# Thirteen weight tiles split inside pass A, new order tables, and a last stage with eight buffer pairs

## The chip, the cores and the metric

One core of a Trainium2 chip. The metric is device time in microseconds of one execution; lower is better. The kernel before takes 4441.65 us (median of three runs, 4437.75 to 4444.85).

## The reference, cut to what matters

Input x is 32 sequences of 512 tokens with 256 channels, float32. Four residual layers follow each other:

```python
x = x + attn_a(layernorm(x))   # latent = x @ Wc_down; 16 query heads of 16, ONE shared key/value head; causal softmax; @ Wc_proj
x = x + ffn(layernorm(x))      # a recurrence over the 32 sequences, see below
x = x + attn_b(layernorm(x))   # 16 heads of 16 with keys and values of their own; causal softmax; @ Wo.T
x = x + ffn(layernorm(x))      # the same weights, the state starts again

def ffn(x):                    # x[t]: one sequence, 512 rows of 256
    c = in_c (the same row for all 512)
    for t in range(32):
        f, i = sigmoid(x[t] @ wf.T + c @ uf.T + bf), sigmoid(x[t] @ wi.T + c @ ui.T + bi)
        g = tanh(x[t] @ wc.T + c @ uc.T + bc)
        c = f * c + i * g
    return tanh(x @ wo.T + c @ uo.T + bo)     # the FINAL state goes into all 32 sequences
```

So the output of an ffn layer can be finished only when all 32 sequences have gone through the recurrence: tanh needs the term of the last state, called the bias here.

## The kernel before, in words

**Stages.** At the start 15 weight tiles of 128 x 512 are loaded and split into a high and a low part (`wh`, `wl`; a product is three matmuls high-high, high-low, low-high), and the first state is made (`first_state`). Pass A does attention A, its residual, and the recurrence of the first ffn, and writes x and the product x @ wo.T (called h) to memory. After it the final state times uo plus bo becomes `c_bias`. Pass B reads both, adds tanh(h + bias) to x, and does attention B and the second recurrence in the same way. The last stage reads x and h of the 32 sequences again and writes x + tanh(h + bias).

**Steps and tables.** A pass goes in steps b = -2 to 32; steps 2 to 29 are one loop body. The work on a sequence is spread over up to four steps (`OFF`: an item with offset 2 works two sequences ahead of the step, one with -1 a sequence behind). A step has 44 units (`UA`): four groups of four heads, eleven score tiles each. For unit u, TensorE (PE) does `e`u, the scores for the exponentials, then the items of its table at u; `x` in its table is the next score tile for the row maxima. ScalarE (ACT) does the exponential of u and then its items, GpSimd (POOL) the causal mask of u and its items, VectorE (DVE) the row maximum of unit (u + 22) modulo 44 and its items, and the DMA queue of SyncE (SP) its items. Each engine goes strictly through its list, so an item that waits holds up all behind it on that engine.

**Items.** `xT` transposes the normalised input, `lat q kv k` and `v` are projections, each split into three parts: `q0` on ACT is the first part, on DVE the rest, `q0+` the second part on ACT and the third on POOL. SP's `wq0` writes the parts to memory and `st0` to `st3` read them back stacked for one group of heads. `m0` to `m3` transpose the row maxima, `d0` to `d3` on SP put them as two rows under the queries, which the exponentials of that group wait for. `p`g.q are the products with the values, `y` and `yT` bring their result back, `o0 o1` are the output projection, `po` the residual and its normalisation, `sT a g c s` the gates and the new state, `h0 h1` the product with wo. `hload b t r x2st` are pass B's reading of h, adding the bias, tanh, sum and store. `lx` and `lxr` are the normalisation of the next input; `load` fetches it.

**Banks.** Results of `BANKED` items go by turns to two work banks of PSUM (`ps_w`); PE claims a bank when the use before last is freed. Row maxima have two banks (`MAX_BANKS`), exponentials three, probabilities eight buffers.

**What the change touches.** SP's weight loads (L359 to L363), DVE's splits (L729 to L738) and `first_state` (L742) ahead of the passes, PE's wait for all weights (L926); both tables (L93 to L130); the bias product `by_token` (L953), whose rows come out with token p of block b on partition p; and the last stage. That reads whole rows, four tokens next to each other on a partition (`rows`), so c_bias goes through memory once to change its layout (L461 to L464). Four buffer pairs (`x_c`, `h_c`, L322, L323) hold x and h of a sequence. DVE adds the bias to h (L920), ACT takes tanh (L724), POOL adds x (L588), SP stores. In SP's loop (`store_c`, L466) each store is followed by the load of the next h for that pair, then by a wait for this store, then by the load of the next x:

```python
sp.wait_ge(sum_c, XC * t + (i + 1))
sp.dma_start(out_c[XC * t + i], x_c[i][:, :, :]).then_inc(out_stored[i], 16)
if not last:
    sp.dma_start(h_c[i], h_rows[XC * t + (XC + i)]).then_inc(c_loaded[i], 16)
    sp.wait_ge(out_stored[i], 16 * t + 16)
    sp.dma_start(x_c[i][:, :, :], x3_c[XC * t + (XC + i)]).then_inc(c_loaded[i], 16)
```

Of the kernel before, what the change touches and what calls it, by code (L numbers as in the profile page):

```python
# [80 lines left out]
for _items, _off in (("lx0 lx1 lx2 lxr lx3 lx4 xT0 xT1 load hload b0 b1 t0 t1 r0 r1 x2st", 2),  # L81
# [154 lines left out]
def build(nc, x, wts, cols, bo_rows, out):  # L236
    ctx = ExitStack()
    with ctx:
# [10 lines left out]
        bias_dram = nc.dram_tensor("bias_dram", (1, T, C), F32, kind="Internal").ap()  # L249
# [65 lines left out]
        bias_stored, bias_loaded = sem("bias_stored"), sem("bias_loaded")  # L315
# [6 lines left out]
        x_c = (x_in, x_res, xn, tok)  # L322
        h_c = (x_new[:, :, :],) + tuple(gate[:, g, :, :].rearrange("p k (a c) -> p (k a) c", c=C) for g in range(3))  # L323
# [33 lines left out]
        def _(sp):  # L357
            sp.dma_start(col[:, :], cols).then_inc(small_loaded, 16)
            for i in range(NW):  # L359

                if i >= 6:
                    sp.wait_ge(w_low, i - 5)
                sp.dma_start(gate[:, (i % 6) // 2, i % 2, :], wts[i]).then_inc(w_raw[i % 6], 16)  # L363
# [93 lines left out]
            x3_c, h_rows, out_c = rows(x3_dram), rows(hb_dram), rows(out)
            for i in range(XC):
                sp.dma_start(x_c[i][:, :, :], x3_c[i]).then_inc(c_loaded[i], 16)
                sp.dma_start(h_c[i], h_rows[i]).then_inc(c_loaded[i], 16)  # L460
# [28 lines left out]
        def _(pool):  # L489
# [644 lines left out]
```

## Time and profile before

| | us |
|---|---|
| median of three runs | 4441.65 |
| the profiled execution, its own time | 4442.3 |
| its span, first to last instruction | 4440.6 |
| PE busy | 4104.4 (92%) |
| DVE busy | 3427.9 (77%) |
| ACT busy | 2531.7 (57%) |
| POOL busy | 1769.6 (40%) |
| mean DMA rate | 105 GB/s |

The shares are averages over stages that differ. The page's 40 slices of 111 us each show PE at 9 tenths except in the first, about the 20th, and the last two, in which DMA is at 5 and 8 tenths. So the profile has to be read stage by stage.

### The profile page before, as it was taken

To read this page: it belongs to the slowest core of one execution; us is meant where nothing else is said; L and a number is where in the kernel's file an instruction comes from. 1 tells how busy PE (TensorE), PEld (TensorE's weight loads), DVE (VectorE), ACT (ScalarE), POOL (GpSimd) and SP (SyncE) were. 2 spreads that over 40 slices of the span, in tenths; PEclk is the share of its full clock that TensorE was granted. 3 is DMA by queue.
4 is the path that set the end of the run, shared out by engine and by line. 5 is a ranking of instruction groups with operands and counts; after the bars stand their busy time and mean duration, and the time that the engine had idled before them with its cause. 6 is when DMAs were issued, how large, how long until landed. Compare 5 with 4: busy or idle time off the path is not lost.

```text
span 4440.6 us, 112726 instructions
## 1 busy us (share of the span) xinstructions
PE 4104.4 (92%) x29072; PEld 2675.6 (60%) x29072; DVE 3427.9 (77%) x11788; ACT 2531.7 (57%) x5027; POOL 1769.6 (40%) x3727
## 2 busy tenths in 40 slices
PE   4999999999999999996899999999999999999920
PEld 2566666666666666665466666666666666666520
DVE  6888888888888888873787888887788788888522
ACT  2666666666566656652466666566566566656511
POOL 2333333333333333332444444444444444444224
PEclk8999999999999999998899999999999999999965
DMA  3222222222222222321544444444444444444258
GB/s 90 81 81 74 79 87 84 79 76 79 81 84 84 76 80 76 89 68 51 136 118 123 120 127 112 123 126 114 126 123 115 122 120 124 114 122 117 59 199 279
DMA packets 358523, 468.12 MB, mean 105 GB/s; under 512 B 54304, under 2 KB 307232, under 8 KB 358432
## 3 DMA queue, kind: packets, MB, share of 16 engines
q1 hardware_dynamic: 358432, 467.07, 36.2%
q8 instruction: 38, 0.62, 0.1%
q14 instruction: 53, 0.43, 0.0%
HBM read 286.53 MB, written 178.26 MB: 105 GB/s over the span
## 4 chain that ended last, share of the span: by engine, by line
PE 86%; issue 6%; ACT 2%; DVE 2%; POOL 2%; DMA 1%; SPq 0%; ACTq 0%; POOLq 0%; DVEq 0%
PE ps_w L934 40%; PE ps_y L1025 14%; PE ps_max L998 12%; PE ps_exp L1010 12%; PE ps_w L950 6%; ACT probs L655 1%; PE ps_w L1050 1%; DVE rest L808 0%; DVE ps_max L790 0%; ACT parts L616 0%; ACT y_raw L660 0%; POOL x_in L588 0%; POOL xn L588 0%; PE ps_w L983 0%; ACT xT_h L605 0%
## 5 line engine op out<-in xcount | busy, mean ns | idle before, releaser
L790 DVE CUSTOM_DVE_ANT_0 ps_max<-ps_max,neg_mask 128x512 f32<-128x512 f32 (+3 forms) x4096 | 1930.1, 513 | 521.4 <-PE ps_max L998 513.3
L514 POOL TENSOR_SCALAR_AFFINE_SELECT probs<-probs 128x128 f32<-128x128 f32 (+2 forms) x2816 | 1004.8, 364 | 2177.3 <-ACT probs L655 2153.8
L655 ACT ACTIVATE probs<-ps_exp 128x512 f32<-128x512 f32 (+1 forms) x2816 | 1457.7, 558 | 404.7 <-PE ps_exp L1010 293.1
L998 PE MATMUL ps_max<-ks,qs 96*128 96x512 bf16 (+3 forms) x4096 | 973.7, 305 | 38.3 <-DVE row_max L790 22.2
L1010 PE MATMUL ps_exp<-qs,ks 98*128 98x512 bf16 (+3 forms) x4096 | 941.9, 302 | 8.5 <-ACT probs L655 5.2
L1025 PE MATMUL ps_y<-probs,v_sb 128*32 128x512 f32 (+3 forms) x8192 | 701.7, 443 | 10.3 <-POOL probs L514 10.1
L998 PEld LDWEIGHTS ps_max<-ks,qs 96*128 96x128 bf16 x4096 | 348.3, 98 | 440.5 <-DVE row_max L790 199.3
L1010 PEld LDWEIGHTS ps_exp<-qs,ks 98*128 98x128 bf16 x4096 | 349.4, 98 | 383.1 <-ACT probs L655 143.5
L790 DVE DVE_READ_ACCUMULATOR2_ANT row_max<- 128x1 f32 x4096 | 578.5, 141 | 0.0
L667 ACT ACTIVATE gate<-ps_w,col 128x512 f32<-128x512 f32 x384 | 263.8, 687 | 549.7 <-PE ps_w L934 549.7
L1025 PEld LDWEIGHTS ps_y<-probs,v_sb 128*32 128x32 f32 x8192 | 195.0, 109 | 293.6 <-issue 172.6
L522 POOL TENSOR_TENSOR parts<-rest,parts 128x512 bf16<-128x512 f32 x224 | 265.8, 1187 | 230.6 <-ACT parts L622 230.6
L934 PE MATMUL ps_w<-c_h,wh 128*128 128x512 f32 x768 | 351.9, 458 | 0.0
L934 PE MATMUL ps_w<-tT_h,wh 128*128 128x512 f32 x768 | 337.7, 440 | 3.3 <-DVE tT_l L778 3.0
L934 PE MATMUL ps_w<-wh,tT_h 128*128 128x256 f32 x1024 | 304.7, 298 | 3.2 <-DVE tT_l L778 3.2
L934 PE MATMUL ps_w<-c_l,wh 128*128 128x512 f32 x768 | 304.7, 397 | 0.0
L934 PE MATMUL ps_w<-tT_l,wh 128*128 128x512 f32 x768 | 304.6, 397 | 0.0
L934 PE MATMUL ps_w<-tT_h,wl 128*128 128x512 f32 x768 | 303.5, 395 | 0.0
L934 PE MATMUL ps_w<-c_h,wl 128*128 128x512 f32 x768 | 303.1, 395 | 0.0
L934 PE MATMUL ps_w<-wl,tT_h 128*128 128x256 f32 x1024 | 286.0, 279 | 0.0
L934 PE MATMUL ps_w<-wh,tT_l 128*128 128x256 f32 x1024 | 285.8, 279 | 0.0
L808 DVE SCALAR_TENSOR_TENSOR rest<-ps_w,parts 128x512 f32<-128x512 f32 x224 | 154.2, 689 | 72.1 <-ACT parts L616 72.1
(104 smaller groups left out, 6483.3 us busy)
## 6 DMA issues: line engine op xcount, KB each, us to landing
scratch<-parts SPq DMA_DIRECT2D x576, 128.0 KB
qs<-scratch SPq DMA_DIRECT2D x256, 192.0 KB, 3.0
qs<-scratch SPq DMA_DIRECT2D x256, 128.0 KB, 3.0
x_dram<-x_new SPq DMA_DIRECT2D x64, 512.0 KB, 3.7
ks<-scratch SPq DMA_DIRECT2D x128, 192.0 KB, 3.4
x_in<-x_dram SPq DMA_DIRECT2D x40, 512.0 KB, 4.7
x_res<-x_dram SPq DMA_DIRECT2D x40, 512.0 KB, 4.2
x_in<-x SPq DMA_DIRECT2D x32, 512.0 KB, 3.8
```

The costliest lines, as they stand in the source:

```text
L514: pool.affine_select(out=pr, in_=pr, compare_op=ALU.is_ge, fill=0.0, base=0, pattern=[[0, k], [1, P]], channel_multiplier=-1).then_inc(S[" ...
L522: pool.tensor_tensor(part[:, 2 if unit % 2 == 0 else 0, :], rest[:, at % 2, :], part[:, 1, :], ALU.subtract).then_inc(S["part3"], 1)
L655: act.activation(probs[:, P_AT[u], 0:used], ps_exp[:, E_AT[u], 0:used], ACT.Exp)\
L667: act.activation(gate[:, g, m, :], ps_w[:, w.slot(use), :], ACT.Tanh, bias=col[:, 2 * g + m:2 * g + m + 1], scale=0.5 if g < 2 else 1.0)\
L790: ins = dve.tensor_tensor_reduce(out=bank, in0=bank, in1=neg_mask[:, T - width:T], scale=1.0, scalar=LOWEST, op0=ALU.add, op1=ALU.max, acc ...
L808: dve.scalar_tensor_tensor(out=rest[:, at % 2, :], in0=ps_w[:, w.slot(use), :], scalar=SCALE if unit % 2 == 0 else 1.0, in1=parts[:, at % ...
L934: ins = pe.matmul(dst, a, b, start=first and i == 0, stop=last and i == n - 1)
L950: ins = pe.transpose(bank[:, b * P:(b + 1) * P], src[:, b, k * P:(k + 1) * P], ident[:, :])
L998: ins = pe.matmul(bank, qs[0:ROWS, 4 * g + j, qb * P:(qb + 1) * P], ks[0:ROWS, 4 * g if ph.shared else 4 * g + j, 0:width], start=True, st ...
L1010: ins = pe.matmul(ps_exp[:, E_AT[u], i * width:(i + 1) * width], ks[0:ROWS + 2, 4 * g if ph.shared else 4 * g + j, kb * P:(kb + 1) * P], q ...
L1025: ins = pe.matmul(ps_y[32 * j:32 * j + 32, T - width:T], v_sb[:, kb, g, v:v + 32], probs[:, P_AT[g * NU + unit], i * width:(i + 1) * width ...
L1050: filled(pe.transpose(claim(w, use)[0:4 * TB, 0:P], row_max[:, g, :, :].rearrange("p h b -> p (h b)"), ident[:, :]), w, use)
```

## The change

It has three parts. (1) x is loaded first, then two weight tiles (those of the latent and the query, and of key and value); DVE splits these two during the first normalisation, and the other thirteen in pass A's step 0, three units apart (after units 5, 8, ... 41). Six of these are loaded at the end of step -1, seven in step 0, each when a raw buffer is free. The first state is made at the end of step 0. PE waits for two weights at step -1 and for all at step 1. (2) Pass A's PE table moves three items by a unit, and pass B's five tables are new. (3) The last stage has eight pairs, in buffers of pass B that are free at its end: x in `ks` and `qs`, h in `probs`, `x_in`, `xn`, `h_in`, `v_next`. SP fills all eight after pass B's own list, each kind when its buffer is free; the next x follows a store of two tiles earlier (`C_LAG`). The bias product takes every fourth token (a strided read of the state), so its rows are in the right layout at once.

```diff
@@ TABLES["A"]["PE"], the three places
-  3: "x", 4: "y3", 5: "q0 x", ...   24: "x", 25: "x g3 a4 x x", ...   39: "x x p3.0", 40: "x", ...
+  4: "x", 5: "y3 q0 x", ...   24: "x g3", 25: "x a4 x x", ...   39: "x x p3.0 x", ...
@@ TABLES["B"]
-        "PE": {0: "q0 x", 1: "p3.2 p3.3 x m1", 2: "x", 3: "y3 x k0", 4: "x", 5: "yT0 x", 6: "yT1",
-               7: "x p0.0 x o0 o1 x x v0 q1", 8: "x x v1 k1 x", 9: "p0.1", 10: "x sT0 sT1", 11: "p0.2 p0.3 x",
-               13: "x a0", 14: "x x g0 x x a1 x", 15: "x g1", 16: "a2", 17: "x x", 18: "g2 a3", 19: "m2",
...
-        "ACT": {0: "q0", 1: "n3 m1", 2: "q0+", 3: "k0 yT0", 5: "yT1 k0+ v0", 6: "q1", 8: "q1+ v1 k1",
...
-        "SP": {0: "hload", 2: "d1", 4: "st3", 7: "wq0", 9: "wk0", 12: "load", 14: "store", 17: "st0",
...
+        "PE": {1: "x", 2: "p3.2 p3.3 x", 4: "x y3 q0 x k0 x x", 5: "yT0 x", 6: "yT1 p0.0 x m1", 7: "x",
+               8: "o0 x", 9: "o1", 10: "x q1 x v0 p0.1", 11: "k1 sT0 p0.2 p0.3 x x m2", 14: "sT1 x v1 a0",
+               15: "x g0", 17: "x x a1 x x g1", 18: "x", 19: "a2 x g2 x x", 20: "y0 a3 x",
...
+        "ACT": {2: "n3 q0 k0", 3: "yT0", 4: "q0+ yT1", 6: "m1", 8: "k0+", 9: "q1", 11: "v0 k1 sT0 m2 sT1",
+               13: "t0", 14: "n0", 15: "v1", 17: "g0", 18: "g1 t1 q1+ g2 g3 m3", 20: "k1+ g4", 22: "n1",
...
+        "POOL": {4: "q0+ b0", 7: "b1 k0+", 9: "por", 10: "w3 r0 r1", 17: "q1+", 18: "w0 k1+", 21: "lxr",
...
+        "SP": {0: "hload", 2: "st3", 4: "wq0", 7: "d1", 9: "wk0", 12: "load", 14: "store", 17: "d2", 19: "st0",
...
+FIRST_WEIGHTS, RAW = 2, 6
+SPLIT_AT = {5 + 3 * (k - FIRST_WEIGHTS): k for k in range(FIRST_WEIGHTS, NW)}
+LOAD_AT = {8 + 3 * (k - RAW - FIRST_WEIGHTS): k for k in range(RAW + FIRST_WEIGHTS, NW)}
-XC = 4
+XC, C_LAG = 8, 2
@@ buffers
-        x_c = (x_in, x_res, xn, tok)
-        h_c = (x_new[:, :, :],) + tuple(gate[:, g, :, :].rearrange("p k (a c) -> p (k a) c", c=C) for g in range(3))
+        x_c = [a[:, 4 * i:4 * i + 4, :].bitcast(F32) for a in (ks, qs) for i in range(4)]
+        h_c = [probs[:, 2 * i:2 * i + 2, :].rearrange("p a (b c) -> p (a b) c", c=C) for i in range(4)] + \
+            [x_in[:, :, :], xn[:, :, :], h_in[:, :, :], v_next[:, :, :, :].rearrange("p b h d -> p b (h d)")]
@@ SP, in step(): the weight loads
+                    if ph.shared and b0 == 0 and u in LOAD_AT:
+                        load_weights(LOAD_AT[u])
+                if ph.shared and b0 == -2:
+                    for k in range(FIRST_WEIGHTS):
+                        load_weights(k)
+                if ph.shared and b0 == -1:
+                    for k in range(FIRST_WEIGHTS, RAW + FIRST_WEIGHTS):
+                        load_weights(k)
@@ SP, after pass B and load_bo()
+            wait(sp, pass_b, "scores_full", NB - 1, UA)
...
+            for i in range(XC):
+                sp.dma_start(x_c[i], x3_c[i]).then_inc(c_loaded[i], 16)
...
+            for i in range(4, XC):
+                sp.dma_start(h_c[i], h_rows[i]).then_inc(c_loaded[i], 16)
+            wait(sp, pass_b, "pv_done", NB - 1, GROUPS * NQ)
+            for i in range(4):
+                sp.dma_start(h_c[i], h_rows[i]).then_inc(c_loaded[i], 16)
-            wait(sp, pass_b, "ln_a", NB - 1, LN_OPS)
-            wait_freed(sp, Bank("B", NB), None, *BIAS)
...
-                if i == 0:
-                    sp.dma_start(tokens(bias_dram)[0], c_bias[:, :, :]).then_inc(bias_stored, 16)
-                    sp.wait_ge(bias_stored, 16)
-                    sp.dma_start(c_bias[:, :, :], rows(bias_dram)[0]).then_inc(bias_loaded, 16)
+            def next_x(t, i):
+                sp.wait_ge(out_stored[i], 16 * t + 16)
+                sp.dma_start(x_c[i], x3_c[XC * t + (XC + i)]).then_inc(c_loaded[i], 16)
@@ store_c
-                        sp.wait_ge(out_stored[i], 16 * t + 16)
-                        sp.dma_start(x_c[i][:, :, :], x3_c[XC * t + (XC + i)]).then_inc(c_loaded[i], 16)
+                        if i >= C_LAG:
+                            next_x(t, i - C_LAG)
+                if not last:
+                    for i in range(XC - C_LAG, XC):
+                        next_x(t, i)
@@ DVE, in step()
+                            if use == "lx2" and ph.shared and b0 == -2:
+                                for k in range(FIRST_WEIGHTS):
+                                    split_weights(k)
+                    if ph.shared and b0 == 0:
+                        if u in SPLIT_AT:
+                            split_weights(SPLIT_AT[u])
+                        if u == UA - 1:
+                            first_state(0)
@@ PE
-            pe.wait_ge(w_low, NW)
+                if ph.shared and b0 == -1:
+                    pe.wait_ge(w_low, FIRST_WEIGHTS)
+                if ph.shared and b0 == 1:
+                    pe.wait_ge(w_low, NW)
-                    blk = slice((2 * i + b) * P, (2 * i + b + 1) * P)
+                    blk = slice(at, T, TB) if by_rows else slice(at * P, at * P + P)
```

## Rows read from the trace of the kernel before

**Rows 1.** Timeline of the start: start, us, engine, line, operation, count, idle before.

```profile
10.77 0.46 POOL L502 TENSOR_SCALAR_AFFINE_SELECT neg_mask<-neg_mask 128x128 bf16<-128x128 bf16 x1
...
11.73 0.42 DVE L735 TENSOR_SCALAR wh<-gate 128x512 fp32r<-128x512 f32 x1
12.18 0.69 DVE L737 SCALAR_TENSOR_TENSOR wl<-gate,wh 128x512 fp32r<-128x512 f32 x1
...
25.20 0.91 DVE L745 MEMSET cell<- 128x1024 f32 x1 [0.16 <-issue]
...
29.05 1.41 DVE L758 BATCH_NORM_STATS2 stats<-x_in 128x6 f32<-128x256 f32 x4
...
32.50 1.38 DVE L772 TENSOR_SCALAR xn<-x_in,mean_var,rstd 128x256 f32<-128x256 f32 x4 [1.57 <-POOL rstd L532]
...
34.03 1.94 PE L950 MATMUL ps_w<-ident,xn 128*128 128x128 f32 x8 [34.03 <-DVE xn L772]
```

**Rows 2.** Stretches: length, busy PE, PEld, DVE, ACT, POOL, granted clock, DMA share, GB/s.

```profile
1000.00:1400.00 400.00, 398.47 (x2857) 256.96 (x2856) 335.44 (x1198) 243.89 (x498) 149.62 (x356) 1.00 0.28 81
...
2400.00:3000.00 600.00, 597.96 (x4299) 400.18 (x4298) 488.31 (x1683) 367.87 (x724) 273.53 (x550) 1.00 0.44 122
```

**Rows 3.** Timeline of PE in pass B, two steps' same transposed maximum, and a stall.

```profile
2506.09 0.27 PE L1050 MATMUL ps_w<-ident,row_max 128*16 128x128 f32 x1
...
2571.52 0.27 PE L1050 MATMUL ps_w<-ident,row_max 128*16 128x128 f32 x1
...
2588.28 0.63 PE L950 MATMUL ps_w<-ident,tok 128*128 128x128 f32 x4 [0.23 <-DVE rest L808]
```

**Rows 4.** Stretches of pass A's step 0 and of the step after.

```profile
76.30:97.00 20.70, 18.93 (x121) 8.82 (x119) 14.60 (x55) 13.74 (x30) 8.58 (x23) 0.93 0.28 76
97.00:119.00 22.00, 13.20 (x70) 4.67 (x69) 16.38 (x72) 7.00 (x15) 6.10 (x14) 0.72 0.25 71
119.00:131.00 12.00, 11.23 (x77) 5.66 (x76) 6.71 (x20) 7.83 (x16) 4.13 (x14) 0.80 0.27 74
131.00:155.00 24.00, 24.00 (x199) 14.40 (x198) 22.68 (x83) 17.50 (x37) 11.58 (x29) 1.00 0.28 84
```

**Rows 5.** Timeline of SP's DMA issues at the end of pass B and of the kernel.

```profile
4248.10 0.37 SPq L421 DMA_DIRECT2D hb_dram<-h_out  x1
4248.53 2.49 SPq L437 DMA_DIRECT2D c_bias<-bo_rows  x4
4255.73 0.33 SPq L459 DMA_DIRECT2D x_in<-x_dram  x1
...
4437.40 0.33 SPq L469 DMA_DIRECT2D result<-tok  x1
```

**Rows 6.** Stretches of the last stage.

```profile
4265.00:4276.00 11.00, 0.00 (x0) 0.00 (x0) 5.38 (x4) 3.17 (x3) 4.67 (x2) 0.50 1.00 389
4296.00:4430.00 134.00, 0.00 (x0) 0.00 (x0) 29.41 (x24) 25.35 (x24) 56.13 (x25) 0.50 0.83 281
```

**Rows 7.** SP's waits from 4296 to 4430: us in total, times, longest.

```profile
SPq L473 <- DMA result<-tok: 23.2, 6, 4.5
```

**Rows 8.** PE's waits from 97 to 119.

```profile
PE ps_exp L1010 <- DMA qs<-m_part: 3.0, 1, 3.0
```

**Rows 9.** DMA issues of the whole run: KB each, us to landing.

```profile
qs<-m_part SPq DMA_DIRECT2D x512, 4.0 KB, 1.7
```

**Rows 10.** Timeline of DVE, ACT and POOL in the last stage's first tiles.

```profile
4266.69 1.23 DVE L920 TENSOR_TENSOR x_new<-x_new,c_bias 128x1024 f32<-128x1024 f32 x1 [11.05 <-DMA c_bias<-bias_dram]
4267.95 1.06 ACT L724 ACTIVATE x_new<-x_new 128x1024 f32<-128x1024 f32 x1 [18.98 <-DVE x_new L920]
4269.09 2.34 POOL L588 TENSOR_TENSOR x_in<-x_in,x_new 128x1024 f32<-128x1024 f32 x1 [48.61 <-ACT x_new L724]
4270.21 2.29 DVE L920 TENSOR_TENSOR gate<-gate,c_bias 128x1024 f32<-128x1024 f32 x1 [2.29 <-DMA gate<-hb_dram]
...
4276.15 3.33 POOL L588 TENSOR_TENSOR xn<-xn,gate 128x1024 f32<-128x1024 f32 x1
```

More of the change, by code:

```diff
@@ L111 @@
     "B": {
[16 rows of a table removed]
-               41: "hst"},
-    },
-}
[16 rows of a table added]
+    },
+}
+WEIGHTS = [W_DOWN_Q, W_KV, W_PROJ, W_F, U_F, W_I, U_I, W_G, U_G, W_O, U_O, W_BQ, W_BK, W_BV, W_BO]
+FIRST_WEIGHTS, RAW = 2, 6
+SPLIT_AT = {5 + 3 * (k - FIRST_WEIGHTS): k for k in range(FIRST_WEIGHTS, NW)}
+LOAD_AT = {8 + 3 * (k - RAW - FIRST_WEIGHTS): k for k in range(RAW + FIRST_WEIGHTS, NW)}
 BIAS = ["bias0", "bias1"]
 FULL_STEPS = (2, NB - 2)
-XC = 4
+XC, C_LAG = 8, 2
 BANKED = ["xT0", "xT1", "lat", "q0", "kv", "k0", "q1", "k1", "v0", "v1", "m0", "m1", "m2", "m3", "y0", "y1", "y2", "y3",
@@ L248, in build @@
         hb_dram = nc.dram_tensor("hb_dram", (NB, T, C), F32, kind="Internal").ap()
-        bias_dram = nc.dram_tensor("bias_dram", (1, T, C), F32, kind="Internal").ap()
         scratch = nc.dram_tensor("scratch", (4, 3, D, 8, T), BF16, kind="Internal").ap()
@@ L314, in build @@
         c_start, bo_loaded = sem("c_start"), sem("bo_loaded")
-        bias_stored, bias_loaded = sem("bias_stored"), sem("bias_loaded")
         c_loaded = [sem(f"c_loaded{i}") for i in range(XC)]
@@ L358, in _, with load_weights @@
             sp.dma_start(col[:, :], cols).then_inc(small_loaded, 16)
[L359 to L363, printed above, removed]
+            def load_weights(k):
+                if k >= RAW:
+                    sp.wait_ge(w_low, k - RAW + 1)
+                sp.dma_start(gate[:, k % RAW // 2, k % 2, :], wts[WEIGHTS[k]]).then_inc(w_raw[k % RAW], 16)
             def write_parts(ph, n, use):
@@ L450, in _ @@
             load_bo()
+            x3_c, h_rows, out_c = rows(x3_dram), rows(hb_dram), rows(out)
+            wait(sp, pass_b, "scores_full", NB - 1, UA)
+            wait(sp, pass_b, "x_stored", XC, 0)
+            wait(sp, pass_b, "ho_stored", XC, 0)
+            for i in range(XC):
+                sp.dma_start(x_c[i], x3_c[i]).then_inc(c_loaded[i], 16)
+            wait(sp, pass_b, "ln_x", NB - 1, LN_OPS)
+            wait(sp, pass_b, "x2_stored", NB - 1, 16)
+            wait(sp, pass_b, "high_e", NB - 1, 2)
+            wait(sp, pass_b, "v_moved", NB - 1, GROUPS)
+            for i in range(4, XC):
[3 more added lines that the diff above has]
+                sp.dma_start(h_c[i], h_rows[i]).then_inc(c_loaded[i], 16)
             wait(sp, pass_b, "x_stored", NB - 1, 16)
             wait(sp, pass_b, "ho_stored", NB - 1, 16)
-            wait(sp, pass_b, "ln_x", NB - 1, LN_OPS)
-            wait(sp, pass_b, "ln_a", NB - 1, LN_OPS)
-            wait_freed(sp, Bank("B", NB), None, *BIAS)
[L457 to L460, printed above, removed]
-                if i == 0:
-                    sp.dma_start(tokens(bias_dram)[0], c_bias[:, :, :]).then_inc(bias_stored, 16)
-                    sp.wait_ge(bias_stored, 16)
-                    sp.dma_start(c_bias[:, :, :], rows(bias_dram)[0]).then_inc(bias_loaded, 16)
+            def next_x(t, i):
+                sp.wait_ge(out_stored[i], 16 * t + 16)
+                sp.dma_start(x_c[i], x3_c[XC * t + (XC + i)]).then_inc(c_loaded[i], 16)
             def store_c(t, last=False):
@@ L468, in store_c @@
                     sp.wait_ge(sum_c, XC * t + (i + 1))
-                    sp.dma_start(out_c[XC * t + i], x_c[i][:, :, :]).then_inc(out_stored[i], 16)
+                    sp.dma_start(out_c[XC * t + i], x_c[i]).then_inc(out_stored[i], 16)
                     if not last:
                         sp.dma_start(h_c[i], h_rows[XC * t + (XC + i)]).then_inc(c_loaded[i], 16)
-                        sp.wait_ge(out_stored[i], 16 * t + 16)
-                        sp.dma_start(x_c[i][:, :, :], x3_c[XC * t + (XC + i)]).then_inc(c_loaded[i], 16)
+                        if i >= C_LAG:
[3 more added lines that the diff above has]
+                        next_x(t, i)
             with sp.Fori(0, NB // XC - 1) as t:
@@ L587, in out_c @@
                     pool.wait_ge(tanh_c, XC * t + (i + 1))
-                    pool.tensor_tensor(x_c[i][:, :, :], x_c[i][:, :, :], h_c[i], ALU.add).then_inc(sum_c, 1)
+                    pool.tensor_tensor(x_c[i], x_c[i], h_c[i], ALU.add).then_inc(sum_c, 1)
             with pool.Fori(0, NB // XC) as t:
@@ L728, in _, with split_weights @@
         def _(dve):
-            for i in range(NW):
-                dve.wait_ge(w_raw[i % 6], 16 * (i // 6 + 1))
-                raw = gate[:, (i % 6) // 2, i % 2, :]
+            def split_weights(k):
+                i = WEIGHTS[k]
+                dve.wait_ge(w_raw[k % RAW], 16 * (k // RAW + 1))
+                raw = gate[:, k % RAW // 2, k % 2, :]
                 used = 512 if i < NW - 1 else P
@@ L735, in _ @@
                 dve.tensor_scalar(wh[:, at], raw[:, 0:used], scale, None, ALU.mult).then_inc(w_high, 1)
-                dve.wait_ge(w_high, i + 1)
+                dve.wait_ge(w_high, k + 1)
                 dve.scalar_tensor_tensor(out=wl[:, at], in0=raw[:, 0:used], scalar=scale, in1=wh[:, at].bitcast(F32),
@@ L900, in step @@
                             item(ph, b, w, use)
-            first_state(0)
-            dve.wait_ge(S["c_low"], 1)
+                            if use == "lx2" and ph.shared and b0 == -2:
[6 more added lines that the diff above has]
+                            first_state(0)
+                            dve.wait_ge(S["c_low"], 1)
             for ph in (pass_a, pass_b):
@@ L914, in _ @@
                     first_state(1)
-            dve.wait_ge(bias_loaded, 16)
             with dve.Fori(0, NB // XC) as t:
@@ L951, in turn, with by_token @@
                 return ins
-            def by_token(bank, i, hi, lo, tile):
+            def by_token(bank, i, hi, lo, tile, by_rows=False):
                 for b in range(2):
-                    blk = slice((2 * i + b) * P, (2 * i + b + 1) * P)
+                    at = 2 * i + b
+                    blk = slice(at, T, TB) if by_rows else slice(at * P, at * P + P)
                     ins = exact(bank[:, b * C:(b + 1) * C],
@@ L1093, in _ @@
                 for i, use in enumerate(BIAS):
-                    filled(by_token(claim(w, use), i, c_h, c_l, U_O), w, use)
+                    filled(by_token(claim(w, use), i, c_h, c_l, U_O, by_rows=not ph.shared), w, use)
                 wait_freed(pe, w, None, *BIAS)
```

32 rows, old and new, of the table TABLES are left out of this document.

## The prediction, made before the change was run

> **What bounds the kernel now.** I read the page's time slices first, then the table by stretches, the timelines of the start and the end, and the waits of TensorE (PE) and of the DMA queue (SP). Four stages show. (a) A start of 34 us in which PE does nothing: VectorE (DVE) splits 15 weight tiles and makes the first state, and only then normalises the first sequence; the first PE transpose stands at 34.03 [rows 1]. (b) Pass A and pass B, bound by PE: 398.5 of 400 us and 598.0 of 600 us busy [rows 2]; a step of B lasts 65.43 us from one transposed maximum to the same one a step later, with one visible stall of 0.23 us [rows 3]. (c) Pass A's step 0, from 76.3 to 131 us, where PE waits: 43.4 of 54.7 us busy, DVE 37.7 [rows 4]. (d) The last stage, from the last store of h at 4248.10 to 4440.6, bound by the transfers' order: 281 GB/s at a DMA share of 0.83, while the same stage shows 389 GB/s at a share of 1.00 for 11 us when many transfers are queued [rows 5, 6]. The difference is SP's own wait: before each new x it waits for a store that it has just issued, 23.2 us in six times for one of the four buffers, 3.9 us each, and about as much for the other three [rows 7].
>
> **Part 1, the start.** Removed ahead of the first normalisation: 13 splits and the first state. In the new order x goes out first on SP, so its data is there well before 11 us; what DVE waits for is then the constants of GpSimd (POOL), ready at 10.77 + 0.46 = 11.23 [rows 1]. From the first statistics to the first transpose it is 34.03 - 29.05 = 4.98 us; the two splits left (2 x (0.42 + 0.69) = 2.2) stand where DVE waited 1.57 us for POOL's reciprocal root [rows 1], so 0.7 to 0.8 of them shows. First transpose at 11.2 + 5.0 + 0.8 = 17.0: **17 us earlier**. The six weight loads behind step -1 are six issues of some 0.62 (four bias loads take 2.49 [rows 5]), 3.7 us of SP; SP there waits for the next group's maxima, which hides them, so I take nothing, and 3.7 if that cover is gone. The seven later ones wait for splits three units older.
>
> Given back in step 0: 12 full splits of 1.06 us start to start and a short one of 0.55, 13.3 us of DVE, and the first state, 29.05 - 25.20 = 3.85, at the step's end: 17.1 us [rows 1]. DVE has 54.7 - 37.7 = 17.0 us idle there [rows 4], so the bounds are nothing and 17.1. By stretch, five splits (5.3) come on 14.60 of 20.7 busy: 19.9, and as the idle time lies in small waits I take +2.5. Four (4.2) come on 16.38 of 22.0; 3 us of that idle time is a PE wait for the maxima's transfer [rows 8], which a split fills only by luck: +2. Three and a half and the state (7.5) come on 6.71 of 12.0: 14.2 in 12, so +4. The step after has no room (22.7 of 24.0 DVE, 24.0 of 24.0 PE [rows 4]). Together +8.5. What is late next is the maxima: PE has two banks for them and stops when DVE is two units behind. Net of part 1: **-8.5** (bounds -17 and 0).
>
> **Part 2, the tables.** Pass A's PE order changes in three places by one unit: nothing. Pass B's tables are new, yet they issue the same instructions (404 PE matmuls a step by the code), and the kinds of matmul change as often (80 changes against 78, counted in the tables), so the step stays at 65.4 us unless a wait is added. Places where I found one: k0 stands six short instructions ahead of yT1, which needs its bank, as before; but DVE now takes another maximum ahead of k0's split, and ScalarE (ACT) does q0 and k0 ahead of unit 3's exponential. Both stretch the 0.23 us stall a little. Around m2, sT1 and v1 three uses of the two work banks follow each other within 2 us. I take +0.15 us a step, **+5 us** over 31 steps; bounds -0.23 (the stall goes, -7) and +0.5 (+16). The moved item with the least room is m1, now behind yT1 and p0.0. To the first exponential of its group the order has o0, o1, q1, v0 and p0.1, an estimated 8 us (four of the step's some 20 large products and a quad); the way of the maxima is the transposition, 0.27 [rows 3], two copies of about 0.3, two issues of some 0.6 and 1.7 to landing [rows 9], about 4 us. So it is covered, with q0's scratch writes ahead of it on SP in what is left.
>
> **Part 3, the last stage.** SP's program still has the last store of h ahead of the prefetch, and that store waits for h1, one of the last products. So the "drain" in which the pairs are filled is short: the store leaves at 4248.10, the four bias loads take SP to 4251.0, and the x loads follow there instead of at 4255.73 [rows 5]. Sixteen loads are 8.39 MB; at 389 GB/s [rows 6] with 1.3 us for the bias rows before them and 1.5 us to the first byte (estimate) they land by 4275.4. The first tile needs h0, the 13th: 4271.3, where before it started at 4266.69 after 11.05 us of waiting for the bias's trip through memory [rows 10]. So the first tile is about 4.6 us **later** than before, and the bias (strided weights read, 24 loads, at most some 5 us more, ready before 4262) is hidden behind the loads. Its sum is done 1.23 + 1.06 + 2.34 later [rows 10], at 4276.1 with gaps.
>
> Then two limits. Transfers: 48 loads and 32 stores are left, 80 x 0.524 = 41.9 MB, at 389 GB/s 107.8 us; with 1.5 us of slow start and 2 us to the last landing, the end is at 4387.5. SP no longer stops it: it waits for the store before the last one, and seven transfers (3.7 MB, 9 us) stand behind that. Compute: DVE's add and POOL's add do not run together. DVE's add issued at 4270.21 took 2.29 us instead of 1.23 and ended 1.1 us after POOL's 2.34 us add; POOL's at 4276.15 took 3.33 beside DVE's [rows 10]. Until now they rarely met. At 3.57 us a tile, 32 tiles from 4271.3 end at 4385.5, plus ACT 1.06 and a store of 3.2 [rows 5, 10]: 4389.8. Two limits so close lose a little to each other; I take 4390.6, **-50 us**. Bounds: 410 GB/s and no meeting of the adds, 4385 (-56); 337 GB/s (281/0.83) or 4.0 us a tile, 4404 (-36).
>
> One rule speaks against the rate. The windows show 389 GB/s over 11 us of loads with the first stores [rows 6]. The Trainium skill, "DMA: Bandwidth & Descriptors", section Bandwidth, says that for transfers between HBM and SBUF the HBM side binds at about 358 GB/s a core; by it the 41.9 MB take 117 us and the last stage gains some 43 instead of 50. The trace disagrees for this core, so the sum goes by the row.
>
> **The sum.** -8.5 + 5 - 50 = -53.5 on the profiled execution's 4442.3 us (span 4440.6), which is 0.65 above the median of the runs: 4388.8, so **4388 us** for a median.
>
> **Rivals.** (1) *The adds' meeting sets the pace.* For: the lengthened adds above; with eight tiles ready DVE has work whenever POOL has. Against: with DVE ahead of POOL by a few tiles they need not alternate. From 4.0 us a tile it decides: 4271.3 + 128 + 4.3 = 4403.6, the last stage gains 37: 4401. (2) *The change doesn't do what it says: the rate stays.* If stores and loads mixed cannot exceed 281 GB/s, whatever is queued, 41.9 MB take 149 us, the end is at 4428, the gain 12: 4426. Against it stand the 389 GB/s with the first stores inside. (3) *Pass B's order makes PE wait for row maxima.* In B the transfer d1 now stands behind q0's scratch writes on SP, and these wait for POOL's third part. If POOL is late, the first exponential of group 1 waits as it does once in step 0, 3.0 us [rows 8]; in each of 31 steps that is 93 us: -8.5 + 93 - 50 = +34.5, 4476, slower. It decides from 1.9 us a step. Against: B's step has 4 us of room by the chain above, and today no such wait in B. (4) *Step 0 serialises the splits:* all 17.1 us unhidden, the start gains nothing: 4397.
>
> **How the numbers follow.** Forecast as summed, 0.66; rival 1, 0.12; rival 4, 0.08; rival 2, 0.07; rival 3, 0.07. A measurement of this kernel can tell about 0.2% (8.9 us) from no change. All but rival 3 are faster by more than that (4426 is 0.35% below 4441.65): faster 0.91, same 0.02, slower 0.07. The range: the bounds combined, partly: -17 - 7 - 56 = -80 all together is unlikely, so I stop at 4366; upwards it takes in rivals 1 and 4 and B at its +0.5 us a step: 4416.
>
> **What would show it.** First PE transpose near 17 us (part 1); step 0 some 63 us long instead of 55, with PE waiting for DVE's row maxima; B's step at 65.4 to 65.6 us; last stage: x loads from about 3 us after the store of h, first add at about 23 us after it, then a DMA share near 1 at 370 to 390 GB/s, SP hardly waiting for stores, DVE's and POOL's adds longer than 1.23 and 2.34. Wrong would be: B's step above 66 us (part 2), a mixed rate under 340 GB/s or a tile every 4.0 us and more (part 3), a first transpose after 22 us (part 1).

## The result and the profile after

The changed kernel takes **4418.79 us** (median of five runs, 4416.03 to 4419.76); before 4441.65 (median of five, 4437.75 to 4444.85). The ratio is 0.9949, 95% interval 0.9936 to 0.9962: faster by half a per cent, where 4388 was forecast and the range ended at 4416. The profiled execution takes 4419.06 us, its span is 4417.3.

The start is about as forecast. PE's first transposition, from the timeline of the changed kernel (start, us, engine, line, operation):

```profile
12.36 0.39 DVE L764 TENSOR_SCALAR wh<-gate 128x512 fp32r<-128x512 f32 x1
...
13.40 0.22 DVE L764 TENSOR_SCALAR wh<-gate 128x128 fp32r<-128x128 f32 x1
...
14.42 1.38 DVE L802 TENSOR_SCALAR xn<-x_in,mean_var,rstd 128x256 f32<-128x256 f32 x4 [0.47 <-POOL rstd L559]
...
15.94 1.94 PE L985 MATMUL ps_w<-ident,xn 128*128 128x128 f32 x8 [15.94 <-DVE xn L802]
```

34.03 became 15.94 [rows 1]. The two splits left do not show: DVE still waits 0.47 us for POOL's root behind them. The second of them is a short one (128x128). Steps 0 and 1 of pass A give part of the gain back. The two steps, each from PE's first exponential of a sequence to that of the next, and PE's waits for row maxima in them, before and then in the changed kernel (before, step 1 has no such wait):

```profile
76.27:132.79 56.52, 45.17 (x286) 20.16 (x284) 39.16 (x153) 29.17 (x62) 19.52 (x51) 0.82 0.26 72
132.79:194.03 61.24, 60.99 (x442) 39.12 (x440) 51.42 (x184) 37.89 (x77) 22.86 (x55) 1.00 0.28 80
...
PE ps_max L998 <- DVE row_max L790: 5.3, 9, 2.0
```

```profile
58.24:117.99 59.75, 46.86 (x285) 20.24 (x284) 51.32 (x179) 29.72 (x63) 22.45 (x51) 0.78 0.42 125
117.99:184.50 66.51, 62.87 (x440) 39.80 (x441) 55.57 (x189) 37.52 (x76) 24.30 (x55) 0.97 0.27 74
...
PE ps_max L1035 <- DVE row_max L820: 9.0, 10, 1.7
PE ps_max L1035 <- DVE row_max L820: 3.3, 1, 3.3
```

Step 0 is 3.2 us longer and step 1 is 5.3 us longer, where the first state (120.44 to 124.30 on DVE) now falls. PE waited for DVE's maxima in step 0 before as well, 5.3 us; now it is 9.0 there and 3.3 in step 1.

Pass B is not as forecast. A step (one transposed maximum to the same one a step later), PE's stall in it, the stretch of [rows 2], and PE's waits from 2500 to 3500 us (us in total, times, longest; the last line is the kernel before):

```profile
2509.42 0.27 PE L1087 MATMUL ps_w<-ident,row_max 128*16 128x128 f32 x1
...
2575.45 0.27 PE L1087 MATMUL ps_w<-ident,row_max 128*16 128x128 f32 x1
...
2582.75 1.06 PE L1062 MATMUL ps_y<-probs,v_sb 128*32 128x512 f32 x8 [0.71 <-POOL probs L541]
```

```profile
2400.00:3000.00 600.00, 592.56 (x4261) 394.81 (x4260) 480.95 (x1672) 355.59 (x715) 269.29 (x550) 1.00 0.43 119
```

```profile
PE ps_y L1062 <- POOL probs L541: 10.8, 15, 0.7
...
PE ps_w L950 <- DVE rest L808: 3.4, 15, 0.2
```

The step is 66.03 us instead of 65.43 [rows 3], and the stall is a new one: a product with the values waits 0.72 us in every step for a mask from POOL. PE is idle for 7.44 of the 600 us instead of 2.04 [rows 2], that is 0.82 us a step instead of 0.22.

The last stage gains what was forecast: SP's queue, DVE and POOL, SP's waits for stores from 4305 to 4417, and two stretches.

```profile
4276.62 0.37 SPq L429 DMA_DIRECT2D hb_dram<-h_out  x1
4277.05 2.49 SPq L453 DMA_DIRECT2D c_bias<-bo_rows  x4
4279.65 1.79 SPq L473 DMA_DIRECT2D ks<-x_dram  x4
...
4300.59 9.10 DVE L956 TENSOR_TENSOR probs<-probs,c_bias 128x1024 f32<-128x1024 f32 x4 [16.44 <-DMA probs<-hb_dram]
4309.62 3.36 DVE L956 TENSOR_TENSOR x_in<-x_in,c_bias 128x1024 f32<-128x1024 f32 x1
...
4315.14 3.33 POOL L615 TENSOR_TENSOR qs<-qs,x_in 128x1024 f32<-128x1024 f32 x1
...
SPq L488 <- DMA result<-qs: 26.7, 10, 3.4
...
SPq L488 <- DMA result<-ks: 6.6, 6, 2.4
```

```profile
4300.00:4350.00 50.00, 0.00 (x0) 0.00 (x0) 48.40 (x16) 16.69 (x16) 47.02 (x15) 0.50 0.93 350
4350.00:4400.00 50.00, 0.00 (x0) 0.00 (x0) 26.79 (x13) 12.90 (x13) 34.02 (x14) 0.50 1.02 407
```

From the last store of h to the end it is 140.7 us, before 4440.6 - 4248.10 = 192.5 [rows 5]. Each add beside the other engine's takes 3.3 us, where DVE's alone took 1.23 [rows 10].

Where the difference of the two executions arises, read at the same item (after minus before):

| item | before | after | difference |
|---|---|---|---|
| first PE transposition | 34.03 | 15.94 | -18.1 |
| last transposed maximum of pass A | 2001.90 | 1994.02 | -7.9 |
| first one of B's third sequence | 2244.58 | 2245.19 | +0.6 |
| first one of B's last sequence | 4140.73 | 4160.14 | +19.4 |
| last store of h | 4248.10 | 4276.62 | +28.5 |
| end of the span | 4440.6 | 4417.3 | -23.3 |

Between the second row and the fifth pass B loses 36.4 us: 8.5 while it starts, 18.8 in 29 steps, 9.1 while it runs empty. The forecast had +5 for all of it. The transposed maximum used as a mark stands five units earlier in PE's new table (m0, from unit 36 to 31). The exponentials keep their places. By them B loses 10.9 us from A's last exponential to the first of B's third sequence (2025.12 to 2253.77 before, 2017.26 to 2256.77 after), 18.2 in the next 28 steps (to 4084.41 and 4105.63) and 7.3 from there to the last store of h.

### The profile page after: what moved, and what is told of

Read it like the earlier page. It is cut to its first block, busy times and chain, and to the rows that moved or that the text cites. A ratio compares the mean times of both kernels' runs of the same rounds, so it can differ in the third digit from the quotient of the medians.

```text
span 4417.3 us, 112536 instructions
## 1 busy us (share of the span) xinstructions
PE 4122.6 (93%) x29072; PEld 2674.5 (61%) x29072; DVE 3459.9 (78%) x11788; ACT 2504.5 (57%) x5027; POOL 1778.3 (40%) x3727
## 4 chain that ended last, share of the span: by engine, by line
PE 84%; issue 6%; ACT 4%; POOL 3%; DVE 2%; DMA 1%; SPq 0%; ACTq 0%; POOLq 0%; DVEq 0%
PE ps_w L969 39%; PE ps_y L1062 14%; PE ps_max L1035 13%; PE ps_exp L1047 11%; PE ps_w L985 6%; ACT probs L682 2%; POOL ks L615 1%; POOL qs L615 1%; PE ps_w L1087 1%; DVE ps_max L820 1%; POOL probs L541 1%; ACT y_raw L687 0%; ACT xT_h L632 0%; PE ps_w L1020 0%; DMA scratch<-parts 0%
## 5 line engine op out<-in xcount | busy, mean ns | idle before, releaser
L1035 PE MATMUL ps_max<-ks,qs 96*128 96x512 bf16 (+3 forms) x4096 | 987.4, 307 | 45.9 <-DVE row_max L820 30.9
L1047 PE MATMUL ps_exp<-qs,ks 98*128 98x512 bf16 (+3 forms) x4096 | 899.1, 302 | 5.7 <-ACT probs L682 2.7
L1035 PEld LDWEIGHTS ps_max<-ks,qs 96*128 96x128 bf16 x4096 | 330.4, 98 | 568.9 <-DVE row_max L820 288.1
L1047 PEld LDWEIGHTS ps_exp<-qs,ks 98*128 98x128 bf16 x4096 | 360.1, 98 | 324.1 <-ACT probs L682 109.9
L969 PE MATMUL ps_w<-c_h,wh 128*128 128x512 f32 x768 | 341.1, 444 | 0.0
L643 ACT ACTIVATE parts<-ps_w 128x512 bf16<-128x512 f32 x224 | 133.4, 596 | 247.3 <-PE ps_w L969 231.5
```

The source lines that it names most:

```text
L643: act.activation(parts[:, at % 2, 0 if unit % 2 == 0 else 2, :], ps_w[:, w.slot(use), :], ACT.Copy, scale=SCALE if unit % 2 == 0 else 1.0) ...
L969: ins = pe.matmul(dst, a, b, start=first and i == 0, stop=last and i == n - 1)
L1035: ins = pe.matmul(bank, qs[0:ROWS, 4 * g + j, qb * P:(qb + 1) * P], ks[0:ROWS, 4 * g if ph.shared else 4 * g + j, 0:width], start=True, st ...
L1047: ins = pe.matmul(ps_exp[:, E_AT[u], i * width:(i + 1) * width], ks[0:ROWS + 2, 4 * g if ph.shared else 4 * g + j, kb * P:(kb + 1) * P], q ...
```

## The experiments

**Pass B's tables undone, and alone.** In the first kernel only `TABLES["B"]` goes back; in the second only `TABLES["B"]` is new:

```diff
@@ the changed kernel
-    "B": { the five new tables }
+    "B": { the five tables of before }
@@ the kernel before: the other way round
```

> The changed kernel with the five tables of pass B as they were before; the start, the split in step 0, pass A's table and the last stage stay changed. Theory (pass B's new tables cost 36 us: 0.64 us in each steady step, 12 us at the change from A to B, 7 us at the end): B's step is 65.4 us again, the last store of h comes about 36 us earlier than in the changed kernel, total 4382 (4377 to 4388). Rival (the loss comes from something else in the change, such as the weights' transfers or buffers of the prefetch): total stays at 4419, B's step at 66.0.

> The kernel before with only the five tables of pass B new. Theory (the new tables cost 36 us by themselves): 4478 (4472 to 4484), B's step 66.0 us. Rival (they cost only together with the new start or the new last stage): 4442 to 4447, step 65.4 to 65.6.

Measured: 4380.17 us (ratio to before 0.9865, 0.9849 to 0.9882) and 4474.19 (1.0075, 1.0058 to 1.0092). The old tables give the changed kernel 38.6 us, the new ones cost the old kernel 32.3. Of the first, the last store of h accounts for 35.5 (4241.10 against 4276.62). The stretch of [rows 2] in the first kernel is what it was before:

```profile
2400.00:3000.00 600.00, 597.98 (x4283) 400.01 (x4277) 485.80 (x1678) 367.49 (x724) 272.32 (x549) 1.00 0.43 121
```

So the tables of pass B, and nothing else in the change, make pass B's loss.

**The start alone and the last stage alone**, each on the kernel before with its tables:

```diff
@@ the first: SP's load_weights, DVE's split_weights and first_state in the steps, PE's two waits
-            pe.wait_ge(w_low, NW)
+                if ph.shared and b0 == -1:
+                    pe.wait_ge(w_low, FIRST_WEIGHTS)
+                if ph.shared and b0 == 1:
+                    pe.wait_ge(w_low, NW)
@@ the second: the buffer pairs, SP's program after pass B, the bias by rows
-XC = 4
+XC, C_LAG = 8, 2
```

> The kernel before with the new start alone (two weight tiles split first, thirteen in step 0, the first state at its end); tables and last stage as before. Theory (18 us gained at the first transpose, 8 to 10 given back in step 0, nothing lost later): 4433 (4430 to 4435), first transpose at 16 us. Rival (the split in step 0 gives back all): 4441. Rival (part of the 36 us that I put down to pass B's tables is lost by the start): above 4441.

> The kernel before with the new last stage alone; start and tables as before. Theory (52 to 55 us gained from the last store of h to the end, nothing lost before it): 4389 (4386 to 4392). Rival (the prefetch into pass B's buffers delays pass B's end): 4393 or more, the last store of h later than at 4248.1 us.

Measured: 4431.27 us (0.9978, 0.9969 to 0.9987) and 4387.17 (0.9881, 0.9865 to 0.9896), beside 4440.73 for before. That is -9.5 and -53.6. In the first the first transposition stands at 15.95 and pass A's second step is 9.0 us early; in the second the last store of h is at 4244.81, so the prefetch delays nothing, and 139.4 us are left behind it. With +32 to +39 for the tables the three parts add up to -31 to -24; -22.9 was measured. Pass A's new order is a small fourth part (below, at the best kernel).

**Which wait makes the 0.7 us a step.** First I took the stalled product for p0.0, whose last mask stands behind k0 on ACT:

```diff
-        "ACT": {2: "n3 q0 k0", 3: "yT0",
+        "ACT": {2: "n3 q0", 3: "k0 yT0",
```

> The changed kernel with one item moved in ScalarE's table of pass B: k0 comes behind the exponential of unit 3 instead of ahead of it. Theory (the steady loss of 0.64 us a step is p0.0's wait for the mask of unit 3, behind that exponential): the wait of TensorE there falls from 0.72 us to 0.2 or less, B's step to 65.5, total 4404 (4400 to 4409). Rival 1 (the wait moves to yT1, which needs k0's bank, or to the parts of k0): step 66.0, total 4419. Rival 2 (the loss sits in GpSimd's wait for r0 and r1): step 66.0, total 4419, p0.0 no longer waiting.

Measured: 4418.77 us. The wait is untouched (10.6 us in 15 steps), so ACT's k0 is not on that path, and both rivals named with it missed the path too, though their total of 4419 came. The product was misread: ahead of it on PE stands the transposition of xn (2514.88 in the changed kernel), which is xT0 at unit 37, so the stalled one is p3.0 at unit 39. What its masks wait for is in the timelines of POOL and DVE around it, in the changed kernel:

```profile
2514.25 0.29 POOL L541 TENSOR_SCALAR_AFFINE_SELECT probs<-probs 128x128 f32<-128x128 f32 x1 [1.28 <-ACT probs L682]
2514.72 1.25 POOL L541 TENSOR_SCALAR_AFFINE_SELECT probs<-probs 128x128 f32<-128x128 f32 x1 [0.18 <-ACT probs L682]
2515.93 0.40 POOL L575 COPY v_sb<-v_next 128x256 f32<-128x256 f32 x1
2516.28 0.54 POOL L541 TENSOR_SCALAR_AFFINE_SELECT probs<-probs 128x128 f32<-128x128 f32 x2
```

```profile
2514.61 1.22 DVE L883 TENSOR_TENSOR c_l<-cell,c_h 128x1024 fp32r<-128x1024 f32 x1
```

A mask that takes 0.29 us elsewhere takes 1.25 while DVE does s1, the subtraction `c_l` with both inputs in SBUF; behind it stands the copy w2 (0.40), and only then the mask that p3.0 needs. Two kernels take these apart:

```diff
@@ the first: s1 elsewhere
-        "DVE": ... 38: "lx4 s1", 40: "xT0", 42: "y2 xT1"},
+        "DVE": ... 38: "lx4", 40: "xT0", 42: "y2 xT1", 43: "s1"},
@@ the second: w2 elsewhere
-        "POOL": ... 31: "w1", 35: "w2"},
+        "POOL": ... 31: "w1", 38: "w2"},
```

> The changed kernel with one item moved in VectorE's table of pass B: s1 (the state's low part, 1.22 us with both inputs in SBUF) from unit 38 to unit 43. Theory (the steady loss is p3.0's wait of 0.75 us; the mask of group 3's third unit takes 1.25 us instead of 0.29 because it runs beside s1, and the copy w2 and the fourth unit's mask stand behind it): that mask takes 0.3 us, p3.0 does not wait, B's step goes from 66.03 to 65.35, 31 steps give some 20 us: 4399 (4395 to 4403). Rival 1 (w2 ahead of the fourth mask makes the wait): step 66.0, 4419. Rival 2 (the long mask and the wait only move to p3.1, beside s1 at its new place): step 65.8 to 66.0, 4412 to 4419.

> The changed kernel with one item moved in GpSimd's table of pass B: the copy w2 from unit 35 to unit 38, as before. Theory (the mask beside s1 makes the larger part of p3.0's wait, w2's 0.40 us the rest): the wait falls from 0.75 to 0.4 us, the step to 65.65, total 4408 (4405 to 4411). Rival 1 of the run above: the wait goes, step 65.3, 4399. If w2 is not on that path: 66.0, 4419.

Measured: 4419.67 us with s1 moved, 4408.31 (0.9924, 0.9907 to 0.9941) with w2 moved. PE's waits from 2500 to 3500, first with s1 moved:

```profile
PE ps_max L1035 <- DVE row_max L820: 10.7, 15, 0.7
```

and with w2 moved:

```profile
PE ps_y L1062 <- POOL probs L541: 5.8, 16, 0.4
```

w2 is settled: its 0.40 us are 0.35 us of every step, as expected. s1 came out otherwise than I expected (4399). The mask that stood beside it, with s1 moved:

```profile
2511.22 0.29 POOL L541 TENSOR_SCALAR_AFFINE_SELECT probs<-probs 128x128 f32<-128x128 f32 x1 [0.18 <-ACT probs L682]
```

So s1 did make the long mask, and p3.0's wait goes entirely although w2 is still in its way: the wait needs both. But a wait of the same size takes its place, PE's for DVE's row maxima at the step's end. DVE works there almost without a gap, and the 1.2 us of s1 hold POOL at one of the two places and PE at the other.

**The change from A to B.** Two kernels move what POOL does there. r0 and r1 wait for ACT's tanh with masks behind them; b0 and b1 stand ahead of k0+:

```diff
@@ the first
-        "POOL": ... 10: "w3 r0 r1", 17: "q1+", 18: "w0 k1+",
+        "POOL": ... 10: "w3", 13: "r0", 17: "q1+", 18: "r1 w0 k1+",
@@ the second
-        "POOL": {4: "q0+ b0", 7: "b1 k0+",
+        "POOL": {4: "q0+", 7: "k0+ b0 b1",
```

> The changed kernel with two items moved in GpSimd's table of pass B: r0 from unit 10 to unit 13 and r1 from unit 10 to unit 18, each right behind the unit after which ScalarE makes its tanh, so that GpSimd no longer waits 5 to 7 us there with masks, k1+ and others queued behind. Theory (that hold makes the 12 us lost at the change from A to B, and none of the steady loss): the change from A to B loses some 4 us instead of 12, B's step stays at 66.0, total 4411 (4407 to 4415). Rival (the hold is covered everywhere): 4419. Rival (the hold also makes the steady loss): step 65.4, 4395.

> The changed kernel with GpSimd's b0 and b1 (2.50 us together) moved behind k0+ (b0 from unit 4, b1 ahead of k0+ in unit 7). Rival (the loss there is the order of the row maxima's products in B's first step, and the 2.5 us are given back): 4419, and the low clock after 2152 us stays as long.

Measured: 4418.9 us and 4417.14 (4412.41 to 4420.82), where 4411 was expected of each. So r0 and r1 cost nothing, and the second can't be told from nothing by its time. The stretch itself says more: from the last transposed maximum of A to the first of B's third sequence. In the changed kernel, in two parts:

```profile
1994.02:2121.31 127.29, 83.11 (x413) 58.50 (x411) 48.14 (x111) 34.37 (x61) 28.65 (x43) 0.75 0.24 70
2121.31:2245.19 123.88, 113.56 (x701) 65.51 (x700) 89.98 (x335) 61.87 (x128) 48.96 (x101) 0.86 0.41 113
```

and with the old tables of B:

```profile
1994.30:2118.96 124.66, 82.05 (x413) 57.12 (x412) 47.84 (x111) 34.55 (x61) 27.80 (x41) 0.77 0.25 74
2118.96:2237.31 118.35, 108.76 (x726) 63.49 (x725) 91.49 (x340) 64.76 (x131) 52.40 (x110) 0.92 0.43 119
```

The granted clock is lower in the second part: a mean of 0.86 over 123.88 us is 2 x 0.14 x 123.88 = 35 us at the lower level (1.2 GHz), 0.92 over 118.35 is 19. Ahead of it, in the first part, PE is busy for 83 of 127 us, with the old tables for 82 of 125. Together the two parts take 238.8 to 243.0 us in the six profiles with B's old tables, 246.7 to 252.0 in the six with the new ones and b0 and b1 where the change put them, and 245.5 and 242.2 in the two where they stand behind k0+ (the second is the next kernel). One profile each, and kernels with the same tables differ by 5 us.

Most of the loss lies in B's step 0, from PE's first exponential of B to that of the second sequence. That step and PE's wait for row maxima in it, before and in the changed kernel:

```profile
2133.96:2188.35 54.39, 47.51 (x314) 23.59 (x313) 40.10 (x158) 31.35 (x65) 26.12 (x57) 0.90 0.46 127
...
PE ps_max L998 <- DVE row_max L790: 3.6, 10, 0.6
```

```profile
2129.03:2190.49 61.46, 52.98 (x314) 26.02 (x313) 41.03 (x159) 31.30 (x66) 26.05 (x57) 0.77 0.40 107
...
PE ps_max L1035 <- DVE row_max L820: 7.1, 10, 1.9
```

Of the 7.1 us more, 5.5 are the same 314 matmuls that keep PE busy longer, at a mean granted clock of 0.77 instead of 0.90, and 1.6 are idle PE. The step takes 53.5 to 54.4 us in the six profiles with the old tables and 60.0 to 61.6 in the six with b0 and b1 ahead. In the two with b0 and b1 behind k0+ it takes 59.0 and 56.2, at clocks of 0.85 and 0.90. The wait for the row maxima hardly changes in these two (6.9 and 6.3 us), which speaks for the rival named in the expectation. So b0 and b1 seem to be part of the loss and the order of the row maxima another part. How much each is, these profiles do not settle.

**Both repairs on POOL together.**

```diff
-        "POOL": {4: "q0+ b0", 7: "b1 k0+", ... 31: "w1", 35: "w2"},
+        "POOL": {4: "q0+", 7: "k0+ b0 b1", ... 31: "w1", 38: "w2"},
```

> The changed kernel with both moves on GpSimd: w2 from unit 35 to 38, and b0 and b1 behind k0+. Theory (w2's 0.35 us a step and the change from A to B are separate): 4408 less 2 to 6, so 4404 (4401 to 4407), B's step 65.65, TensorE's wait for the masks 0.36 us a step. Rival (b0 and b1 give nothing): 4408.

Measured: 4404.85 us (0.9923, 0.991 to 0.9937), where w2 alone gave 4408.31 (0.9924). The median is the expected sum, but the ratios are equal and the runs of the two overlap (4402.82 to 4408.72 with w2 alone, 4403.14 to 4411.4 with both), so the rival, that b0 and b1 give nothing, is not ruled out. In the profile the clock of the second part is back at 0.92, where b0 and b1 alone left it at 0.89 over 121.2 us:

```profile
2118.80:2237.29 118.49, 107.52 (x701) 63.06 (x700) 89.45 (x335) 62.16 (x128) 48.92 (x101) 0.92 0.44 118
```

**What sets the end of the last stage.** B's old tables, and x added by DVE too, behind the next tile's bias, with POOL's adds taken out:

```diff
             with dve.Fori(0, NB // XC) as t:
                 for i in range(XC):
                     dve.wait_ge(c_loaded[i], 32 * t + 32)
                     dve.tensor_tensor(h_c[i], h_c[i], c_bias[:, :, :], ALU.add).then_inc(bias_sum, 1)
+                    if i:
+                        add_x(t, i - 1)
+                add_x(t, XC - 1)
```

> The changed kernel with pass B's tables of before, and in the last stage VectorE also adds x (each behind the next tile's bias add, none on GpSimd). Theory (two limits in turn: VectorE's and GpSimd's adds exclude each other and set 3.28 us a tile for the first 17 tiles, then the transfers set 3.75 us a tile): the adds take 1.2 us each, the transfers are the limit earlier, the stage ends 4 to 9 us earlier, total 4371 to 4376 against 4380 with the adds on two engines. Rival (the transfers set the end all along): 4380 within 2 us. Rival (adds in one engine's order, with tanh between them, are slower): above 4383.

Measured: 4374.36 us (0.9851, 0.9834 to 0.9867), some 6 us under the same kernel with the adds on two engines; the intervals of the two ratios overlap. Two of DVE's adds and a stretch:

```profile
4265.04 1.22 DVE L949 TENSOR_TENSOR ks<-ks,probs 128x1024 f32<-128x1024 f32 x1
4266.18 1.22 DVE L954 TENSOR_TENSOR probs<-probs,c_bias 128x1024 f32<-128x1024 f32 x1
```

```profile
4280.00:4300.00 20.00, 0.00 (x0) 0.00 (x0) 12.74 (x11) 5.28 (x5) 0.00 (x0) 0.50 1.03 414
```

The adds fall from 3.3 to 1.22 us, and the transfers then run at 401 to 420 GB/s from 4280 to 4360. In the profiles the stage itself, from the last store of h to the end, takes 137.8 to 141.8 us in the nine kernels with the adds on two engines, and 134.3 and 135.3 in the two with all adds on DVE. So the adds do cost some of the stage. The 137.8 is the same kernel with the adds on two engines, so the stage gives 3.5 us of the 6, just under the 4 to 9 expected of it.

**The best of all.** The same, with pass A's PE table of before too:

```diff
-        "PE": {0: "lat x", 2: "p3.2 p3.3 x m1", 4: "x", 5: "y3 q0 x", 6: "x", ...
+        "PE": {0: "lat x", 2: "p3.2 p3.3 x m1", 3: "x", 4: "y3", 5: "q0 x", 6: "x", ...
```

> The new start, all tables as before (pass A's too), the new last stage with x added on VectorE. Theory (pass A's new order costs 0.05 us a step): 4372 (4369 to 4376). Rival (pass A's order costs nothing): 4374.

Measured: 4371.84 us (0.9841, 0.9828 to 0.9854). The 2.5 us less can't be told from none by the times. The profiles do tell it: a step of pass A (29 steps, from the first transposed maximum of its third sequence to that of its last) takes 61.16 to 61.22 us in the five kernels with A's old order and 61.25 to 61.34 in the nine with the new one, so A's new order costs some 0.1 us a step, 2 to 3 us in all. This kernel beats both kernels: 1.6% under before, and some 47 us under the changed kernel.

## Why the prediction was wrong

**Part 1 was right in size.** -17 forecast at the first transposition, -18.1 found; +8.5 forecast to be given back, +8.6 found at step 1's second transposed maximum (154.98 became 145.50); net -9.5 by its own kernel. What is late next was named: PE waiting for DVE's maxima. Two readings were off. The second tile split ahead is the short one, so step 0 has 13 full splits and not 12 and a short one, and the start has 0.6 us less. And the forecast had all of the +8.5 in step 0, "some 63 us long instead of 55"; step 0 gave back 3.2 us (56.5 became 59.75), and 5.3 were given back in the step after, where the first state falls.

**Part 3 was right in size.** -50 forecast; 51.8 by the trace, 53.6 by its own kernel. x loads 3.0 us after the store of h, first add 24.0 after it (23 forecast). The two limits came in turn, not together: 3.28 us a tile through the adds for the first half (the forecast took 3.57), then 407 GB/s. Of the signs, "SP hardly waiting for stores" did not come: SP waits 33.3 us for them in 16 waits, but the transfers do not run short by it, with a DMA share of 0.93 and then 1.02. The bound of 4385 at 410 GB/s is 4382 by the forecast's own terms, which changes nothing. The rule that was weighed against the rate, from the Trainium skill, "DMA: Bandwidth & Descriptors", section Bandwidth, gives some 358 GB/s a core; the rows are above it also for loads and stores mixed: 407 and 401 to 420. The same section of the Trainium skill says that this is a core's share when both cores of an HBM domain stream. Here one core works, and the rows agree with that.

**Part 2 failed: "the step stays at 65.4 unless a wait is added", +5 us.** The term was mis-sized: by the traces it is 36 us, by the two kernels 32 to 39. The count of instructions was no mistake in itself: the traces have 468 matmuls a step in both kernels, not the 404 of the forecast, but the same number. What failed is the step from there to "the step stays": the waits that a new order adds were looked for in too few places, and at the two ends of the pass not at all.

- In the step: +0.15 us forecast with an upper bound of +0.5, +0.65 found (18.8 / 29). I looked for waits where PE's banks and ACT's order had changed (k0, yT1, m2) and not at the step's end. There p3.0 had gone from unit 41 to 39, s1 from 41 to 38, and w2 from 38 to 35, ahead of p3.0's last mask (unit 36). Of the new wait of 0.72 us, w2 is 0.35; without s1 beside the mask there is no wait at all, but s1 costs as much five units later. The old stall of 0.23 [rows 3] is gone, so the two waits explain about 0.5 of the 0.65. By PE's idle time (0.82 us a step instead of 0.22) another 0.1 are gaps too short for the list of waits, and the last 0.05 are longer busy time of PE; no run isolates these two.
- The meeting itself was in my rows: DVE and POOL adds that do not run together [rows 10]. I used it for the last stage alone. The Trainium skill, "SBUF — State Buffer", section Who interferes with whom, says that a DVE instruction with two SBUF inputs excludes a GpSimd instruction that reads SBUF. The rows here agree: the mask takes 1.25 us beside `c_l` instead of 0.29.
- Where B starts and runs empty, I costed nothing: by PE's exponentials it is +10.9 and +7.3. There the filling work of the neighbouring sequences is missing, and orders that a full step hides show. In step 0, +7.1, PE waits longer for row maxima (7.1 us instead of 3.6) and runs at a lower clock (0.77 instead of 0.90). b0 and b1 ahead of k0+ delay k0's writes by 2.5 us (b0 and b1 take 2.50 from 2095.00 in the changed kernel); that they are behind the lower clock is likely and not shown. In the last sequence's step, +5.4 (56.9 became 62.3), the longest new wait in the changed kernel is this:

```profile
PE ps_w L985 <- DVE tok L802: 3.6, 1, 3.6
```

It is sT0, which transposes the normalised result of o0 and o1. It stands two units behind o1 instead of three, and q1, v0 and k1 between them have no sequence left to work on. This wait is in all eight profiles with B's new tables and in none of the six with the old ones; no run moved sT0, so its share of the 5.4 us is not tested.

- Pass A's new order was put at nothing; by the profiles it costs 2 to 3 us.

**The rivals.** Rival 3 named the right side of the account, the order of B, but another wait: PE waits for POOL's masks, not for the maxima's transfer. At 0.65 us a step it stayed far below the 1.9 from which it would have decided. Rivals 2 and 4 were wrong (407 GB/s; 8.6 of 17.1 us given back). Rival 1 had the mechanism of the stage's first half, but at 3.28 us a tile and not the 4.0 from which it would have decided. The sign that I had put down for part 2, "B's step above 66 us", is what came.

## What to carry to other kernels

A new order of the same instructions is not free because nothing was added: list, for each engine, what now stands directly ahead of the item that the bound engine needs next, and price each of these by its duration, on POOL and DVE as well as on PE. Where two engines exclude each other in one stage of the profile, look for the same pair (two SBUF inputs on DVE, a POOL operation) in all the others. And a loop's order has to be checked for its first and last steps too: there nothing covers it, and lost time can be paid twice, as in B's step 0: 1.6 us of idle PE came with 5.5 us of slower matmuls.

## What the runs showed of the hardware that I had not expected

The change from A to B varies by some 5 us between kernels with the same tables, and the clock with it: 0.85 to 0.89 over its second part with the new tables as changed, against 0.91 to 0.93 in six profiles with the old ones. The same 314 matmuls of B's step 0 kept PE busy for 47.5 us at a mean granted clock of 0.90 and for 53.0 at 0.77. So a few us of delay in a stretch where PE is often idle may cost more than their own length. And where loads and stores queue without waiting for each other, one core moved 400 to 420 GB/s for 80 us, with a share of busy DMA engines of 1.02 to 1.03.
